# Last layers in half-column steps, spread over more of the group; gathers of later groups spaced alike

## What was changed

The steps of layers one and two take half of the 512 batch columns each, so that a group has eight steps of the first layer, four of the second and one of the third, thirteen in all. The weights of each tile are thus loaded twice. Steps of the first layer stand ten units apart, those after them fourteen. A step of the second layer waits for the four outputs of its own half. The costs by which the schedule is made follow the halved steps, and the spacing of gathers, 1.5, 1.6, 1.7 and 1.8 us for the four groups, becomes 1.5 us for all.

```diff
-MLP_STEPS = N1 // P128 + N2 // P128 + 1
+HALF = GB // 2
+L1_STEPS, L2_STEPS = 2 * N1 // P128, 2 * N2 // P128
+MLP_STEPS = L1_STEPS + L2_STEPS + 1
...
-MLP_APART = 10
+MLP_APART, LAST_APART = 10, 14
...
-    return at + 0.01 * (m + 1) if g == GROUPS - 1 else int(at) + 8.6 + MLP_APART * m
+    if g == GROUPS - 1:
+        return at + 0.01 * (m + 1)
+    return int(at) + 8.6 + MLP_APART * min(m, L1_STEPS) + LAST_APART * max(m - L1_STEPS, 0)
...
-SPACE_US = (1.5, 1.6, 1.7, 1.8)
+SPACE_US = (1.5, 1.5, 1.5, 1.5)
...
-        return 6.15 if step[2] < 4 else 3.6 if step[2] < 6 else 0.7
+        return 3.08 if step[2] < L1_STEPS else 1.8 if step[2] < L1_STEPS + L2_STEPS else 0.7
...
-                    if x < 4:
-                        act.activation(h1[:, x, :rows], out, ACT.Relu, bias=b1s[:, x:x + 1]).then_inc(mlp_out, 1)
...
+                    if x < L1_STEPS:
+                        m, half = divmod(x, 2)
+                        act.activation(h1[:, m, HALF * half:HALF * half + HALF], out, ACT.Relu, bias=b1s[:, m:m + 1]
                                        ).then_inc(mlp_out, 1)
...
-                elif x < 4:
+                elif x < L1_STEPS:
+                    m, half = divmod(x, 2)
+                    cols = slice(HALF * half, HALF * half + HALF)
...
-                        last = pe.matmul(Ups[:, slot, 0, :size], w1s[:, k % ZT, P128 * x:P128 * (x + 1)], z[:, k, :size],
+                        last = pe.matmul(Ups[:, slot, 0, :HALF], w1s[:, k % ZT, P128 * m:P128 * (m + 1)], z[:, k, cols],
                                          start=n == 0, stop=n == ZT - 1)
...
-                elif x < 6:
+                elif x < L1_STEPS + L2_STEPS:
+                    m, half = divmod(x - L1_STEPS, 2)
+                    cols = slice(HALF * half, HALF * half + HALF)
                     for k in range(4):
-                        if x == 4:
-                            pe.wait_ge(mlp_out, g * MLP_STEPS + k + 1)
...
+                        if m == 0:
+                            pe.wait_ge(mlp_out, g * MLP_STEPS + 2 * k + half + 1)
+                        last = pe.matmul(Ups[:, slot, 0, :HALF], w2s[:, k, P128 * m:P128 * (m + 1)],
+                                         h1[:, k, cols], start=k == 0, stop=k == 3)
```

More of the change, by code:

```diff
@@ L702, in _ @@
                     if g > 1:
-                        act.wait_ge(mlp_done, (g - 2) * MLP_STEPS + 4)
+                        act.wait_ge(mlp_done, (g - 2) * MLP_STEPS + L1_STEPS)
                     act.copy(z[:, z0_tile(g), :rows], Zps[:, 0, :rows]).then_inc(z0_copied, 1)
@@ L707, in _ @@
                     if g:
-                        act.wait_ge(mlp_done, (g - 1) * MLP_STEPS + 4)
+                        act.wait_ge(mlp_done, (g - 1) * MLP_STEPS + L1_STEPS)
                     if g and 2 * x - 1 == H2:
@@ L719, in _ @@
                     slot = U_AT[("mlp", g, x)] % U_SLOTS
-                    out = Ups[:, slot, 0, :rows]
+                    out = Ups[:, slot, 0, :HALF]
                     if g == 0 and x == 0:
@@ L723, in _ @@
                     act.wait_ge(mlp_done, g * MLP_STEPS + x + 1)
-                    if x < 4:
-                        act.activation(h1[:, x, :rows], out, ACT.Relu, bias=b1s[:, x:x + 1]).then_inc(mlp_out, 1)
-                    elif x < 6:
-                        act.activation(z[:, H2 + x - 4, :rows], out, ACT.Relu, bias=b2s[:, x - 4:x - 3]
+                    if x < L1_STEPS:
+                        m, half = divmod(x, 2)
+                        act.activation(h1[:, m, HALF * half:HALF * half + HALF], out, ACT.Relu, bias=b1s[:, m:m + 1]
                                        ).then_inc(mlp_out, 1)
+                    elif x < L1_STEPS + L2_STEPS:
+                        m, half = divmod(x - L1_STEPS, 2)
+                        act.activation(z[:, H2 + m, HALF * half:HALF * half + HALF], out, ACT.Relu,
+                                       bias=b2s[:, m:m + 1]).then_inc(mlp_out, 1)
                     else:
@@ L938, in _ @@
                             pe.wait_ge(z_done, Z_COUNT[s])
-                        last = pe.matmul(Ups[:, slot, 0, :size], w1s[:, k % ZT, P128 * x:P128 * (x + 1)], z[:, k, :size],
+                        last = pe.matmul(Ups[:, slot, 0, :HALF], w1s[:, k % ZT, P128 * m:P128 * (m + 1)], z[:, k, cols],
                                          start=n == 0, stop=n == ZT - 1)
                     last.then_inc(mlp_done, 1)
-                elif x < 6:
+                elif x < L1_STEPS + L2_STEPS:
+                    m, half = divmod(x - L1_STEPS, 2)
+                    cols = slice(HALF * half, HALF * half + HALF)
                     for k in range(4):
-                        if x == 4:
-                            pe.wait_ge(mlp_out, g * MLP_STEPS + k + 1)
-                        last = pe.matmul(Ups[:, slot, 0, :size], w2s[:, k, P128 * (x - 4):P128 * (x - 3)],
-                                         h1[:, k, :size], start=k == 0, stop=k == 3)
+                        if m == 0:
+                            pe.wait_ge(mlp_out, g * MLP_STEPS + 2 * k + half + 1)
+                        last = pe.matmul(Ups[:, slot, 0, :HALF], w2s[:, k, P128 * m:P128 * (m + 1)],
+                                         h1[:, k, cols], start=k == 0, stop=k == 3)
                     last.then_inc(mlp_done, 1)
@@ L950, in _ @@
                     for k in range(2):
-                        pe.wait_ge(mlp_out, g * MLP_STEPS + 5 + k)
+                        pe.wait_ge(mlp_out, g * MLP_STEPS + L1_STEPS + 2 * k + 2)
                         for t in range(TILES[g]):
```

## The computation

```python
e = jnp.stack([tbl_0[ids[:, 0]], ..., tbl_39[ids[:, 39]]], axis=1)   # 2048 x 40 x 64
viW = jnp.einsum('bpd,pde->bpe', e[:, i_idx, :], W)                  # 780 pairs
z = jnp.einsum('bpe,bpe->bp', viW, e[:, j_idx, :])
h = jnp.concatenate([z, dense_ctx], axis=1)                          # 2048 x 796
h = jnp.maximum(h @ W_top1 + b_top1, 0.0)                            # 512 wide
h = jnp.maximum(h @ W_top2 + b_top2, 0.0)                            # 256 wide
y = h @ W_top3                                                       # 2048 x 1
```

## Where the time went without the edit

| what | value |
|---|---|
| median of 3 runs (lowest to highest) | 1154.45 us (1153.89 to 1156.03) |
| the profiled execution: own time, span | 1154.75 us, 1152.7 us |
| granted clock of TensorE, share of full speed | 0.999 |
| TensorE busy | 1127.8 us (98%) |
| VectorE busy | 980.2 us (85%) |
| ScalarE busy | 866.9 us (75%) |
| GpSimd busy | 694.9 us (60%) |
| chain that ended last | PE 82%, DVE 8%, issue 5%, ACT 4%, DMA 1% |

### Its profile

The page is one execution under the profiler, slowest core; times in us unless marked ns, Lnnn a source line. Parts: engine busy times, 40 slices in busy tenths (PEclk is TensorE's granted clock), DMA queues, the critical chain, the costliest instruction groups (busy, mean ns, idle before and its releaser), DMA issues.

```text
span 1152.7 us, 46094 instructions
## 1 busy us (share of the span) xinstructions
PE 1127.8 (98%) x17504; PEld 412.8 (36%) x17504; DVE 980.2 (85%) x899; ACT 866.9 (75%) x6885; POOL 694.9 (60%) x834
## 2 busy tenths in 40 slices
PE   6999999999999999999999999999999999999998
PEld 2333333333333333333333333333333333333333
DVE  8699999999775889999975779999986678999960
ACT  1488899889265879999556678999936588999951
POOL 7766565555667667677667656776666666641200
PEclk9999999999999999999999999999999999999999
DMA  6434233333323223332432223323342322322110
GB/s 172 129 90 110 63 94 87 77 79 78 102 70 80 75 60 92 94 89 74 109 90 62 71 63 88 88 65 97 73 115 60 82 67 68 90 75 77 54 32 0
DMA packets 77067, 93.40 MB, mean 81 GB/s; under 512 B 17009, under 2 KB 60801, under 8 KB 76717
## 3 DMA queue, kind: packets, MB, share of 16 engines
q1 hardware_dynamic: 57360, 70.50, 21.2%
q0 software_dynamic: 19456, 19.96, 9.1%
q10 hardware_dynamic: 32, 0.01, 0.0%
HBM read 79.91 MB, written 0.01 MB: 69 GB/s over the span
## 4 chain that ended last, share of the span: by engine, by line
PE 82%; DVE 8%; issue 5%; ACT 4%; DMA 1%; SPq 0%; DVEq 0%
PE Ups L897 33%; PE Zps L917 17%; PE Ups L890 15%; PE Ups L939 9%; DVE P L813 5%; ACT PB L685 3%; PE Ups L876 3%; PE Ups L861 3%; PE Ups L946 2%; DVE PB L801 2%; DMA V<-tbl 1%; DVE zB L770 1%; PE Ups L927 0%; ACT V L693 0%; PE Ups L869 0%
## 5 line engine op out<-in xcount | busy, mean ns | idle before, releaser
L685 ACT ACTIVATE PB<-PB 128x64 f32<-128x64 f32 x3408 | 815.4, 242 | 95.2 <-DVE PB L801 92.1
L813 DVE TENSOR_TENSOR P<-Ups,V 128x1024 f32<-128x1024 f32 x504 | 598.9, 1216 | 91.1 <-PE Ups L897 88.4
L665 POOL DMA_INDIRECT stage<-tbl,idx x512 | 485.5, 948 | 276.2 <-PE Ups L897 96.6
L685 ACT ACTIVATION_READ_ACCUMULATOR PB<-PB 128x1 f32 x3408 | 641.9, 188 | 0.0
L897 PE MATMUL Ups<-V,wf 64*32 64x512 f32 x8384 | 535.2, 591 | 7.1 <-DVE P L813 2.9
L801 DVE TENSOR_TENSOR PB<-Ups,VN 128x1024 f32<-128x1024 f32 x256 | 311.8, 1218 | 22.5 <-PE Ups L890 20.1
L917 PE MATMUL Zps<-P,sel 64*32 64x512 f32 x4192 | 282.5, 590 | 0.0
L890 PE MATMUL Ups<-wf,V 64*32 64x512 f32 x4096 | 275.6, 591 | 1.8 <-DVE P L813 1.2
L897 PEld LDWEIGHTS Ups<-V,wf 64*32 64x32 f32 x8384 | 152.9, 107 | 285.9 <-issue 165.9
L640 POOL TENSOR_TENSOR PB<-PB 128x512 f32<-128x512 f32 (+4 forms) x160 | 97.5, 610 | 69.3 <-DVE PB L801 58.6
L917 PEld LDWEIGHTS Zps<-P,sel 64*32 64x32 f32 x4192 | 81.1, 107 | 138.4 <-issue 134.0
(11 more groups left out here) (36 smaller groups left out, 167.3 us busy)
## 6 DMA issues: line engine op xcount, KB each, us to landing
wf<-w_units SPq DMA_DIRECT2D x336, 160.0 KB
P<-V SPq DMA_DIRECT2D x80, 128.0 KB
stage<-tbl,idx POOLq DMA_INDIRECT x512
V<-tbl SPq DMA_DIRECT2D x8, 250.0 KB
w1s<-w SPq DMA_DIRECT2D x1, 1792.0 KB, 9.5
VN<-tbl,idx POOLq DMA_INDIRECT x96
w2s<-w SPq DMA_DIRECT2D x1, 512.0 KB, 9.8
idx<-ids SPq DMA_DIRECT2D x1, 240.0 KB, 14.8
```

Source lines behind the costliest of these rows:

```text
L665: pool.indirect_dma_start(out=natural_rows(m, t)[:, D * f:D * f + D], out_offset=None, in_=tables[field][:, :], in_offset=bass.IndirectOff ...
L685: last = act.activation(p, p, ACT.Copy, accum_out=zB[:, t, at:at + 1])
L813: dve.tensor_tensor(p, Ups[:, slot, :, :rows], v, ALU.mult).then_inc(mul_done, 1)
```

## Expected

The prediction took TensorE to bound the kernel wherever the last layers stand. Adding 6.5 us for goings in and out, less 3 us from shorter stalls and 0.3 us at the end, gave about +3 us: 1157 us, range 1150 to 1162.

## On the chip

Change in run time: +0.5%.

After the change the kernel took 1161.06 us (median of 8 runs, 1159.96 to 1162.01) against 1155.53 us for the kernel before (8 runs). The ratio is 1.005, with a 95% interval from 1.0039 to 1.0061: 5.5 us slower. The profiled execution has a span of 1159.4 us against 1152.7; these two lie 6.7 us apart, a little more than the medians.

The account below looks back on a forecast made before the run.

Parts of the forecast that it names:

- TensorE bounds, and evening out VectorE's work frees little.: Wherever the last layers stand: TensorE bounds; at 450 to 490 us both engines are nearly full, so relieving VectorE frees little.
- The rival: Full stretches, some 400 us in three groups: VectorE sets the pace, 10 us return, about 1151 us; faster had chance 0.29.
- 18 x 0.36 = 6.5 us.: Three groups, six more layer steps in each: every step costs 0.36 us for going in and out, 6.5 us added.
- The halved matmuls cost half each.: Layer steps: each halved matmul was taken to cost half of a whole one, 0.429 us for 512 columns back to back.
- 3 us from shorter stalls.: Behind a layer step: shorter stalls of VectorE and ScalarE were estimated to give back 3 us.
- 0.3 us at the end.: At the end of the kernel: the halved last activation was to save 0.3 us.
- Closer gathers move nothing.: On the path that TensorE bounds: closer spacing of the gathers was to change nothing.

## Looking back

### Why the prediction was right

**The main cause.** TensorE is full in groups two to four: before the change it waited for 3.5 us in 820. A layer step uses the full array, among units that use it in tiles of 64x32, and costs 0.36 us beyond its own matmuls: 0.20 us going in and 0.16 us coming out, the same for steps of 512 and of 256 columns. The change replaced seven layer steps per group by thirteen, most of them by themselves, and so raised the goings in and out of full-array steps in three groups from 68 to 88. With just as many halved matmuls, but both halves of a tile of outputs side by side (70 goings in and out), the kernel took 1155.00 us, as before the change (ratio 0.9998); as made, it took 1161.06 us. The 6 us between them are what 18 goings in and out at 0.36 us, 6.5 us, let expect. Added by themselves to the kernel before, 54 tiny full-array products cost 24.7 us; as many in the units' own tile shape cost 2.6 us.

The Trainium skill, TensorEngine Tiling (Array Packing), Key Properties, says that changing the tiling mode drains TensorE. The traces agree that such a change costs time, and give the price here: 0.36 us for both ways, with float32 matmuls of 512 columns around. They don't show how much of it is the drain: the first weight load of the new shape isn't loaded ahead either.

**"TensorE bounds, and evening out VectorE's work frees little."** Right, and this was the step on which the direction hung. At 450 to 490 us VectorE went from 39.7 to 36.2 busy us of 40 and its share of the chain of the whole span from 8% to 5%, without the time falling. The rival was that VectorE paced the full stretches, that TensorE had some 1.5 us in 40 to spare there (38.5 us of matmuls), and that 10 us would come back. It is refuted, and its slack was a misreading: the 716 instructions behind the 38.5 us include those of three transposes, which with their going in and out fill the 40 us.

**"18 x 0.36 = 6.5 us."** The cost of eighteen more layer steps that each go into the full array and out. Right in price. In number it was 20, since the schedule also put transposes elsewhere; some stand alone that had stood beside a layer step. That is 7.2 us, or 7.1 with the two transposes at 0.32 us.

**"The halved matmuls cost half each."** Nearly: 0.216 against 0.429 / 2 = 0.2145 us back to back. For the 432 of three groups this is about 0.6 us.

**"3 us from shorter stalls."** What VectorE and ScalarE would give back; no row stood behind this estimate, and it was the term that was too large. The spans differ by 6.7 us; 7.2 for the goings in and out, 0.6 for the matmuls and 0.7 because group one ended later leave -1.8 us for stalls. With the halves side by side the same sum (0.7 + 0.6 + 0.6, spans equal) leaves -1.9 us. TensorE's own waits say the same: in groups two to four they came to 3.5 us before the change, 1.9 us after it and 1.7 us with the halves side by side. Giving back 3 us would have taken nearly all of them. All of this is from single profiled executions.

**"0.3 us at the end."** It was zero: the last activation took 0.48 instead of 0.69 us, but the 144 shorter matmuls took it back, and both kernels need 40.7 us from the last group's transposes of its sums to the end.

**"Closer gathers move nothing."** Right for whole steps: alone they gave a ratio of 1.0002. What it missed is that the halved steps need them. With the old spacing and halved steps the kernel took 1194.68 us, and transposes of the last group waited 17.2 us for gathered rows, while the granted clock of TensorE fell to a mean of 0.83 in one stretch. Worked out from the schedule, the reason is that it allows three gathers in a whole first-layer step and one in a halved one.

So the forecast of +3 us (1157 us) had the right mechanism and the right side, and half of the 5.5 us measured. The size held less well than that sounds: 1161.06 us lies 0.9 us below the upper end of the range, and "slower" had a chance of only 0.48. The terms explain the gap. Of the profiled spans' 6.7 us, 3.2 were forecast; 1.2 are the overrated relief, 0.7 the two further goings in and out, 0.6 the somewhat dearer matmuls, 0.7 the later end of group one, and 0.3 the relief at the end that didn't come.

### What to carry to other kernels

When an engine is full, splitting a step for the sake of another engine pays only if the split is free on the full one: count how often TensorE changes its tiling shape, and put full-array steps side by side. If a step is split, see what else took its length as a measure; here the number of gathers that a first-layer step allowed fell from three to one. A neighbour that looks busy for 39.7 of 40 us needn't be the bound if the other engine is full too.

### What the runs showed of the hardware

- Going from 64x32 tiles to the full array cost 0.20 us and back 0.16 us, the same for steps of 512 columns (6.21 us against 6.01 back to back) and of 256 (3.22 against 3.02). For a transpose it was 0.16 us each way: four instructions take 0.59 us, eight take 1.02 us, so four cost 0.43 us of their own.
- Weight loads of 128x128 float32, each 190 ns, stayed hidden behind matmuls of 256 columns that followed each other every 216 ns. Doubling their number in the layers raised PEld's busy time by some 51 us and a matmul's distance from 214.5, half of 429, to 216 ns.
- Late gathers cost more than their own waits. With halved steps and the old gather spacing, transposes waited 17.2 us in four pieces and the steps behind them another 8.3 us; the granted clock (0.91, 0.83 and 0.96 in three stretches of 40 us, 1.00 before) took an estimated 9.2 us more. The kernel lost 39 us, four of them to goings in and out.
- Group one ended (start of the transposes of its sums) at 291.7 to 292.0 us in the four profiled kernels with the old gather spacing and at 292.6 to 293.8 us in the three with the closer one, though group one's own matmuls are the same. Why the closer gathers cost 0.6 us or more there was not tested.
